# Attention on one core: products with values as two parts of 256 columns, two slots apart

## The edit

Every batch's products with values are now two parts: a batch of one piece becomes two of 256 columns, a batch of two pieces keeps them. The second part comes two slots after the first for all batches. Nothing is held to the group's last slot: batch 7's parts are in slots 0 and 2 of the next group and batch 8's in slots 4 and 6. ScalarE's copies of the sums move from slots 1 and 6 to slots 3 and 7. The scores, the maxima units and their order are unchanged.

```diff
 LAG = 2 * HG
-LAST_VALUES = LAG - HG
-Y_COPY_SLOTS = (1, LAG - 2)
+Y_COPY_SLOTS = (3, LAG - 1)
+
+PARTS = []
+for _pieces in KINDS:
+    if len(_pieces) == 1:
+        _kt, _q, _w = _pieces[0]
+        PARTS += [[(_kt, _q, _w // 2, 0), (_kt, _q + _w // 2, _w // 2, _w // 2)]]
+    else:
+        PARTS += [[(*_pieces[0], 0), (*_pieces[1], _pieces[0][2])]]
 
 def values_at(s):
-    return [(b, i) for b in range(N_BATCH - 1) for i in range(len(KINDS[b]))
-            if min(HG * b + LAG + 2 * i, N_SLOT - 1) == s]
+    return [(slot // N_SLOT and -1, b, i) for b in range(N_BATCH) for i in range(2)
+            for slot in (HG * b + LAG + 2 * i,) if slot % N_SLOT == s]
...
             def values(n, r, b, i):
...
-                col = sum(w for _, _, w in KINDS[b][:i])
-                kt, q, w = KINDS[b][i]
+                kt, q, w, col = PARTS[b][i]
                 for j in range(HG):
                     ins = nc.tensor.matmul(y_ps[q // CH][j * HROW:(j + 1) * HROW, q % CH:q % CH + w],
                                            v_st[r][:, kt, j, :], prob[:, (HG * b + j) % N_PBUF, col:col + w],
-                                           start=(kt == 0), stop=False, skip_group_check=True)
-                if i == len(KINDS[b]) - 1:
+                                           start=(kt == 0 and i == 0), stop=False, skip_group_check=True)
+                if i == 1:
                     ins.then_inc(pv_done, 1)
...
-                    if s == LAST_VALUES and not first:
-                        values(n - 1, (r - 1) % N_RING, N_BATCH - 1, 0)
                     for d, i in units_beside(s):
                         if in_range(n + d, i):
                             maxima_unit(n + d, (r + d) % N_RING, turn + (r + d) // N_RING, i)
-                    for b, i in values_at(s):
-                        values(n, r, b, i)
+                    for d, b, i in values_at(s):
+                        if d == 0 or not first:
+                            values(n + d, (r + d) % N_RING, b, i)
...
-            values(N_GROUP - 1, (N_GROUP - 1) % N_RING, N_BATCH - 1, 0)
+            for s in range(LAG):
+                for d, b, i in values_at(s):
+                    if d < 0:
+                        values(N_GROUP - 1, (N_GROUP - 1) % N_RING, b, i)
```

## The computation

```
scores = jnp.einsum('bhqd,bhkd->bhqk', q, k) * scale        # b=4, h=16, t=1024, d=8
scores = jnp.where(causal[None, None], scores, -jnp.inf)
att = jax.nn.softmax(scores, axis=-1)
y = jnp.einsum('bhqk,bhkd->bhqd', att, v)
```

## Baseline

| what | value |
|---|---|
| time, median of 3 runs | 755.1 us (753.08 to 755.99) |
| time of the profiled execution | 751.82 us |
| its span | 750.1 us |
| TensorE matmul (PE) busy | 663.4 us (88%) |
| VectorE (DVE) busy | 620.9 us (83%) |
| ScalarE (ACT) busy | 369.9 us (49%) |
| GpSimd (POOL) busy | 152.9 us (20%) |
| chain that ended last, by engine | PE 60%, DVE 15%, SP's queue 9%, issue 6%, DMA 5%, ACT 4% |
| products with values (L1114) | 1536 records, 165.9 us busy, mean 504 ns |
| granted TensorE clock, mean | 0.937 of full speed |

### One profiled run, no edit

The page is one execution under the profiler, slowest core; times in us unless marked ns, Lnnn a source line. Parts: engine busy times, 40 slices in busy tenths (PEclk is TensorE's granted clock), DMA queues, the critical chain, the costliest instruction groups (busy, mean ns, idle before and its releaser), DMA issues.

```text
span 750.1 us, 15813 instructions
## 1 busy us (share of the span) xinstructions
PE 663.4 (88%) x4660; PEld 312.3 (42%) x4660; DVE 620.9 (83%) x1261; ACT 369.9 (49%) x722; POOL 152.9 (20%) x218
## 2 busy tenths in 40 slices
PE   0699996986999999999999999999999998866997
PEld 0694332543344343434433343343334333663443
DVE  3957898898989888989989898999889936457887
ACT  0220000454037777777777777777777785320000
POOL 3800001365001212221211221122112121200000
PEclk9999999898559999999999999999999999756999
DMA  9000000144110111110111111011111023200101
GB/s 287 4 1 0 0 0 0 43 144 174 62 44 8 47 46 25 38 51 30 25 48 40 23 40 50 24 29 51 38 23 45 10 61 120 66 0 0 29 28 56
DMA packets 34051, 33.93 MB, mean 45 GB/s; under 512 B 9952, under 2 KB 24544, under 8 KB 34016
## 3 DMA queue, kind: packets, MB, share of 16 engines
q1 hardware_dynamic: 34016, 33.50, 14.9%
HBM read 22.11 MB, written 10.75 MB: 44 GB/s over the span
## 4 chain that ended last, share of the span: by engine, by line
PE 60%; DVE 15%; SPq 9%; issue 6%; DMA 5%; ACT 4%; DVEq 1%; POOL 1%; ACTq 0%; POOLq 0%
PE bank L1114 15%; PE bank L1009 13%; PE bank L1095 12%; PE bank L1082 9%; SPq L396 6%; DVE pmax L889 5%; ACT prob L686 3%; PE bank L979 3%; DMA den<-y_sb 2%; PE bank L1078 2%; SPq L416 2%; DVE stats L718 2%; PE bank L971 2%; DVE xn L735 1%; DVE prob L838 1%
## 5 line engine op out<-in xcount | busy, mean ns | idle before, releaser
L889 DVE TENSOR_REDUCE pmax<-bank 128x1 f32<-128x512 f32 (+2 forms) x576 | 359.2, 680 | 31.7 <-PE bank L1082 28.7
L686 ACT ACTIVATE prob<-bank 128x512 f32<-128x512 f32 x576 | 309.7, 605 | 134.3 <-PE bank L1095 132.0
L1082 PE MATMUL bank<-stack_k,stack_q 48*128 48x128 bf16 (+2 forms) x1280 | 207.7, 275 | 6.5 <-DVE pmax L889 3.8
L1095 PE MATMUL bank<-stack_q,stack_k 50*128 50x512 bf16 (+3 forms) x768 | 188.0, 332 | 13.0 <-ACT prob L686 12.5
L1114 PE MATMUL bank<-prob,v_st 128*32 128x512 f32 (+3 forms) x1536 | 165.9, 504 | 0.5 <-POOL prob L592 0.5
L592 POOL TENSOR_SCALAR_AFFINE_SELECT prob<-prob 128x512 f32<-128x512 f32 x128 | 79.7, 641 | 368.6 <-ACT prob L686 368.6
L1009 PE MATMUL bank<-xnt_all,ews 128*128 x256 | 117.3, 616 | 6.3 <-DVE acc L794 4.3
L1095 PEld LDWEIGHTS bank<-stack_q,stack_k 50*128 50x128 bf16 x768 | 57.2, 95 | 157.6 <-ACT prob L686 134.2
L1082 PEld LDWEIGHTS bank<-stack_k,stack_q 48*128 48x128 bf16 x1280 | 89.9, 97 | 71.4 <-DVE pmax L889 53.6
L799 DVE SCALAR_TENSOR_TENSOR acc<-bank,neg_b,acc 128x512 f32<-128x512 f32 x112 | 82.6, 749 | 10.4 <-PE bank L1009 5.3
L1009 PEld LDWEIGHTS bank<-xnt_all,ews 128*128 128x128 f32 x256 | 49.5, 197 | 68.8 <-issue 59.2
(11 more groups left out here) (88 smaller groups left out, 378.9 us busy)
## 6 DMA issues: line engine op xcount, KB each, us to landing
parts_dram<-parts SPq DMA_DIRECT2D x16, 384.0 KB, 3.5
stack_q<-parts_dram SPq DMA_DIRECT2D x32, 96.0 KB
stack_k<-parts_dram SPq DMA_DIRECT2D x32, 96.0 KB
x_sb<-x SPq DMA_DIRECT2D x4, 512.0 KB, 5.6
stack_q<-parts_dram SPq DMA_DIRECT2D x32, 64.0 KB
stack_k<-parts_dram SPq DMA_DIRECT2D x32, 64.0 KB
y_dram<-y_sb SPq DMA_DIRECT2D x64, 32.0 KB
y_sb<-y_dram SPq DMA_DIRECT2D x8, 256.0 KB, 2.9
```

Of the source, the lines that this page charges most:

```text
L686: nc.scalar.activation(prob[:, s % N_PBUF, :], st_ps[s % N_RING][:], ACT.Exp, scale=SCALE).then_inc(exp_done, 1)
L889: ins = nc.vector.tensor_reduce(pmax[:, j, qt:pieces[-1][0] + 1:step, c:c + 1], work[w][:].rearrange("p (a t) -> p a t", t=tiles * P), AX. ...
L1082: ins = nc.tensor.matmul(work[w][:, col:col + tiles * P], stack_q[r][rows, j // 2, qt * P:(qt + 1) * P], stack_k[r][rows, j // 2, k0 * P:( ...
L1095: ins = nc.tensor.matmul(st_ps[s % N_RING][:, col:col + w], stack_k[r][rows, j // 2, kt * P:(kt + 1) * P], stack_q[r][rows, j // 2, q:q + ...
```

## Timing with the edit

New time over old: 1.0294, so slower.

| | before | after |
|---|---|---|
| median | 755.76 us (10 runs) | 780.8 us (10 runs) |
| profiled execution, its span | 751.82, 750.1 us | 774.73, 773.0 us |
| TensorE busy (PE) | 663.4 us (88%) | 671.6 us (87%) |
| VectorE busy (DVE) | 620.9 us (83%) | 617.9 us (80%) |
| mean granted TensorE clock | 0.937 | 0.891 |

The change made the kernel slower by 2.9%: ratio 1.0294, 95% interval 1.0245 to 1.0344 (the ratio leaves disturbed runs out, the medians do not).

What follows compares the result with a forecast made beforehand. TensorE was taken to set the pace, VectorE close behind. Winning 1.4 us of waits against 0.9 us of cost gave 0.5 us a group, 8 us in all: 747 us, range 736 to 761 us.

Steps and rivals of the forecast that it cites:

- what bounds the stage: In the sixteen groups of four heads, TensorE (76.26 us busy of 80) sets the pace, VectorE (71.61) close behind.
- the fixed price: Two parts hold TensorE 0.15 us longer per batch; six batches split anew: 0.9 us a group, 14 us over sixteen groups.
- two thirds of the 2.2 us of ScalarE waits: TensorE's three or four waits a group for exponentials, about 0.6 us each; 1.4 us of 2.2 taken as won.
- The ceiling that the forecast read from VectorE: VectorE's own work, 90% of the time, limits what can be won to 2.5 us a group.
- a wait removed from TensorE wins nothing: Claimed for places where VectorE's reductions already follow one another; no separate size given.
- The way to the other side: TensorE nearly full, waits merely move to VectorE, 14 us cost stays: 769 us; slower by over 0.5% had chance 0.25.
- a third of the waits is won: Milder case: only a third of TensorE's waits for exponentials in the groups is won, giving about 757 us.
- The two copies of the sums: ScalarE's copies move by one or two slots, with the products using their banks four slots later; given no time.

## Review

### Why the prediction was wrong

The forecast was 747 us, faster; measured were 780.8 us against 755.76, slower by 2.9%.

**The main cause of the outcome.** The change made the first half of each group faster, and VectorE then reached the reciprocal of the previous group's denominators before they had landed. It reached it 13.2 us after a group's start where it had been 15.0 us, while the denominators land after 15 to 16 us, behind twelve stack loads in SyncE's in-order queue. VectorE waited about 2 us, TensorE stopped with it, and behind each such stop the granted clock lay at 0.50 for 3 to 17 us. With that one reciprocal moved from slot 18 of the group's 36 to slot 24 the changed kernel took 733.9 us: 47 us less by the medians, 40 us by the profiled spans, and 3.0% faster than the kernel before. That the transfer's place in the queue sets its time is read from the traces; no run moved the transfer itself.

**Right: what bounds the stage, and the fixed price.** That TensorE sets the pace with VectorE close behind held. The forecast took a block of 256 columns at 0.57 us and so 0.15 us more for a batch in two parts; the chain after the change has 0.57 us for each, and over a whole group the products take 0.9 us more in it (9.4 to 10.3 us, with the reciprocal in slot 24 before and after), as forecast.

**Mis-sized, on the side of the gain.** The forecast took two thirds of the 2.2 us of ScalarE waits in a group, against 0.9 us of cost: 0.5 us a group. With the reciprocal in slot 24, a group of the kernel before lasted 26.04 us, and one of the changed kernel, with TensorE's groups written out as well, 23.92 us: 2.1 us, four times as much. The chain that ended last says why. All of ScalarE's exponentials left it, 2.4 us a group and not 1.4, and so did 0.7 us of VectorE's maxima and 0.3 us in which nothing is named, which the forecast had no term for: 3.5 us won, against 1.4 us more of matmuls. The ceiling that the forecast read from VectorE was 2.5 us a group; its own row (71.61 us busy of 80, in a group of 26.4 us) gives 2.8. From 26.48 us in the kernel before to 23.92 us it is 2.6, with VectorE 97% busy.

**The step that failed.** The forecast stopped at the engines: "a wait removed from TensorE wins nothing" where VectorE's reductions follow one another. It did not ask what else in a group keeps its own time, and so its sum had no term for VectorE's wait for the denominators, nor for the half clock behind a stop of TensorE. With both, and the stops of the loop told below, a group lasted 28.4 us where it had been 26.5: 1.9 us longer, where the forecast had 0.5 us shorter. The wait was there in the trace of before, mostly 0.2 to 0.8 us at each reciprocal, and the SyncE queue showed why. A wait that short means that the transfer lands just as it is asked for, so whatever makes the engines faster turns into waiting: slots 0 to 17 became 1.8 us faster, and in the group looked at the wait grew from 0.4 to 2.0 us.

**The way to the other side.** The forecast named one: waits that merely move to VectorE, nothing won, 14 us of fixed cost, 769 us (and about 757 us if a third of the waits is won, where its own terms give 758). Waits did move to VectorE, but for a DMA, and they cost more than they lasted. With TensorE's groups written out and the reciprocal in slot 18 a group lasted 28.47 us, with the reciprocal in slot 24 23.92 us: 4.55 us, of which TensorE stood still for 2.30. The other 2.25 us are put down, by subtraction, to the half clock behind the stop; the clock was not varied by itself.

**A second cost that the forecast had not: the loop.** TensorE's loop body holds three groups, and a group went from 242 matmul records to 290. With weight loads and the sequencer's own instructions, the traces hold about 1,700 TensorE records for a pass before and about 1,990 after. Three of the four passes then began with a stop of 2.5 to 2.9 us in which TensorE waited for no engine; the trace of before has none. Written out, the same matmuls ran without it. With the reciprocal in slot 24 in both, that took the kernel from 733.9 to 717.2 us, 16.7 us, while the three stops themselves last 8.2 us. With the reciprocal in slot 18 it took away nothing (781.3 against 780.8 us): a group that stopped at its start reached slot 18 late enough to find the denominators there. That the larger body is what brings the stop is read from this; the body was not varied in small steps.

The Trainium skill, in "Runtime: NRT & Kernel Launch", section "Instruction fetch mechanics", says that instructions are fetched ahead in sequence only, and that a taken branch to a place outside the buffer waits for a fetch. By that rule, the stops at the beginning of a pass and their absence in straight code both fit. The page gives TensorE's buffer as 2,048 instructions; no run here shows its size.

The two copies of the sums, which moved from slots 1 and 6 to 3 and 7, were given no time. The denominators are read from these copies, so a later copy could have delayed them. The trace agrees that it did not: the second copy was over 5.8 us after the group's start (443.60 against 437.79 us; before the change 6.1 us, 405.95 against 399.82), and SyncE was issuing stack loads until 10.2 us after it.

### What to carry to other kernels

Before making a stage faster, list what in it keeps its own time (transfers behind others in an in-order queue, a reciprocal that waits for one) and how much slack each has; a wait that is already 0.4 us means none. When a change that should help loses more than its added work, look for stops of TensorE of 2 us and the granted clock behind them, then move the consumer later before giving up the change. And look at the first instructions of each pass of a loop whose body has grown.

### What was not expected of the hardware

A stop of TensorE cost about twice its length. In the changed kernel all thirteen stops in the groups, from 1.63 to 2.94 us, were followed by a stretch in which the granted clock was 0.50, up to 17 us long, while the one of 0.83 us in the kernel before, at 389 us, left it at 1.00 (the columns: stretch, length, busy time of PE, PEld, DVE, ACT and POOL, granted clock, DMA share, GB/s):

```profile
388.00:390.00 2.00, 1.17 (x10) 0.38 (x6) 1.19 (x3) 1.32 (x3) 1.48 (x3) 1.00 0.14 21
390.00:396.00 6.00, 6.00 (x61) 2.50 (x60) 5.80 (x13) 3.54 (x7) 1.23 (x2) 1.00 0.02 3
```

The Trainium skill, in "TensorE: Matmul & The Clock Gate", section "HAM oscillation — how this bites in real kernels", describes a matmul loop whose waits for DMA let the clock fall to half, so that the next stretch starts slow. This case's trace agrees in kind: a wait of 2.04 us at 452 to 454 us, and 0.50 until 471 us.
